# Layer 0's linear attention: value and output weights multiplied once on the chip, and the context product feeding the queries directly

## What was changed

By the order in which products may be taken, k (x Wv) Wo is k (x (Wv Wo)). The first turn transposes Wv on TensorE, multiplies it by Wo, and copies the product to where Wv's columns stood beside Wq. Each turn's values are then already multiplied by Wo, so one product of keys and values gives what the scaling by the keys' sums takes: the second product (L770) and the copy of the transposed context by ScalarE are gone in all four turns. In the first turn, queries and values of both sequences now follow the keys of both; Wo's load is issued before a wait, not behind it. On VectorE the scaling now precedes the masking of the keys.

```diff
--- before.py
+++ after.py
@@ -308,7 +308,9 @@
         qmax, qsum = sb2("qmax", [P, TB]), sb2("qsum", [P, TB])
         krec, qrec = sb2("krec", [P, DT]), sb2("qrec", [P, TB])
         v_lin, kN = [[x[:, 0, k, :].rearrange("p (t d) -> p t d", t=TB) for x in probsT] for k in range(2)]
-        qT, ctxT, kvo = sb2("qT", [P, DT * S]), sb2("ctxT", [P, DT, D]), sb2("kvo", [P, DT, D])
+        qT, kvo = sb2("qT", [P, DT * S]), sb2("kvo", [P, DT, D])
+
+        wv, wvT = sb("wv", [P, DT, D]), sb("wvT", [P, DT, D])
         src = [x[:, :, :].rearrange("p t (a s) -> p (t a) s", s=S) for x in g["patch"]]
         mask_row, mask_col = [x[:, 2, :] for x in rows], sb2("mask_col", [P, TB])
         mask_bias = sb2("mask_bias", [P, S], BF16)
@@ -350,7 +352,7 @@
         kexp, qexp, vlin_r = sig("kexp", DT), sig("qexp", TB), sig("vlin_r", TB)
         kN_psum, kN_r = sig("kN_psum", 1), sig("kN_r", 1)
         qT_psum, qT_r = sig("qT_psum", 1), sig("qT_r", 1)
-        ctx_psum, ctx_r = sig("ctx_psum", 1), sig("ctx_r", 1)
+        wvT_psum, wvT_r, wvo_psum, wvo_r = sem("wvT_psum"), sem("wvT_r"), sem("wvo_psum"), sem("wvo_r")
         rec_r, kvo_psum, kvo_r = own("rec_r", 3), sig("kvo_psum", 1), sig("kvo_r", DT)
         lin_psum, xb1 = sig("lin_psum", 1), sig("x_plus_lin_bias", 1)
         x1 = own("x1_ready", TB)
@@ -416,10 +418,10 @@
             sp.dma_start(k_w[:, :, :], a["L0_attn_Wk"].rearrange(KT, p=P)).then_inc(s_key, 16)
             sp.dma_start(qv_w[:, :, 0:D], a["L0_attn_Wq"].rearrange(KT, p=P)).then_inc(s_qv, 16)
+            sp.dma_start(lin_out_w[:, :, :], a["L0_attn_Wo"].rearrange(KT, p=P)).then_inc(s_lin, 16)
             sp.wait_ge(s_qv, 32)
             for out, src_ap in bias_loads[0:1]:
                 sp.dma_start(out, src_ap).then_inc(s_bias, 16)
-            sp.dma_start(lin_out_w[:, :, :], a["L0_attn_Wo"].rearrange(KT, p=P)).then_inc(s_lin, 16)
             load_src(0, 0)
             for out, src_ap in const_loads[0:1]:
                 sp.dma_start(out, src_ap).then_inc(s_const, 16)
@@ -567,7 +569,7 @@
         def _(act):
             act.dma_start(identf[:, :], a["c_ident"]).then_inc(s_ident, 16)
             act.dma_start(x_all[:, TB:2 * TB, :], x_tiles[:, TB:2 * TB, :]).then_inc(s_x[1], 16)
-            act.dma_start(qv_w[:, :, D:2 * D], a["L0_attn_Wv"].rearrange(KT, p=P)).then_inc(s_qv, 16)
+            act.dma_start(wv[:, :, :], a["L0_attn_Wv"].rearrange(KT, p=P)).then_inc(s_qv, 16)
             act.wait_ge(s_ident, 16)
             act.activation(identb[:, :], identf[:, :], ACT.Copy).then_inc(s_cast, 1)
@@ -590,6 +592,9 @@
                 B, last = [(i, 0), (i, 1)], [(i - 1, 0), (i - 1, 1)]
                 for b in B:
                     evac(xnT[b[1]][:, :], bank[b[1]][0][:, :], [N1["xt"](b)], N1["xts"].sem)
+                if first_turn:
+                    evac(wvT[:, :, :].rearrange("p j i -> p (j i)"), bank[1][2][:, :], [(wvT_psum, 1)], wvT_r)
+                    evac(qv_w[:, :, D:2 * D], bank[1][3][:, :].rearrange("p (c d) -> p c d", c=DT), [(wvo_psum, 1)], wvo_r)
                 for b in B:
                     h = b[1]
                     if not first_turn:
@@ -611,8 +616,6 @@
                         top_exps(b)
                 for b in B:
                     evac(qT[b[1]][:, :], bank[b[1]][0][:, :], [qT_psum(b)], qT_r.sem)
-                for b in B:
-                    evac(ctxT[b[1]][:, :, :].rearrange("p a c -> p (a c)"), bank[b[1]][2][:, :], [ctx_psum(b)], ctx_r.sem)
                 for b in B:
                     evac(xnT[b[1]][:, :], bank[b[1]][2][:, :], [N2["xt"](b)], N2["xts"].sem)
@@ -701,32 +704,52 @@
                     pe.wait_ge(*N1["xn"](b))
                     transpose_rows(pe, bank[b[1]][0], xn[b[1]], identf).then_inc(N1["xt"].sem, 1)
-                for b in B:
-
+                def keys(b):
                     h = b[1]
                     pe.wait_ge(*N1["xts"](b))
-                    if first_turn:
-                        pe.wait_ge(s_key, 16)
-                    else:
-
-                        pe.wait_ge(*N3["var"](last_pair[h]))
                     for c in range(DT):
                         for k in range(DT):
                             last = pe.matmul(bank[h][1][:, c * S:(c + 1) * S], k_w[:, k, c * P:(c + 1) * P],
                                              xnT[h][:, k * S:(k + 1) * S], start=(k == 0), stop=(k == DT - 1))
                     last.then_inc(key_psum.sem, 1)
-                    if first_turn:
-                        pe.wait_ge(s_qv, 32)
-                    if not first_turn:
-                        turn_routed(last_pair[h])
-
-                        pe.wait_ge(*(kraw_r if h else vb_r)(b))
+
+                def queries_values(b):
+                    h = b[1]
                     for t in range(TB):
                         for k in range(DT):
                             last = pe.matmul(bank[h][2 + t][:, :], xnT[h][:, k * S + t * P:k * S + (t + 1) * P],
                                              qv_w[:, k, :], start=(k == 0), stop=(k == DT - 1))
                         last.then_inc(qv_psum.sem, 1)
-                    if not first_turn:
+
+                if first_turn:
+                    pe.wait_ge(s_qv, 32)
+                    for j in range(DT):
+                        for c in range(DT):
+                            last = pe.transpose(bank[1][2][:, j * D + c * P:j * D + (c + 1) * P], wv[:, c, j * P:(j + 1) * P], identf[:, :])
+                    last.then_inc(wvT_psum, 1)
+                    pe.wait_ge(s_key, 16)
+                    keys(B[0])
+                    pe.wait_ge(wvT_r, 1)
+                    pe.wait_ge(s_lin, 16)
+                    for c in range(DT):
+                        for j in range(DT):
+                            last = pe.matmul(bank[1][3][:, c * D:(c + 1) * D], wvT[:, j, c * P:(c + 1) * P], lin_out_w[:, j, :],
+                                             start=(j == 0), stop=(j == DT - 1))
+                    last.then_inc(wvo_psum, 1)
+                    keys(B[1])
+                    pe.wait_ge(wvo_r, 1)
+                    for b in B:
+                        queries_values(b)
+                else:
+                    for b in B:
+
+                        h = b[1]
+                        pe.wait_ge(*N3["var"](last_pair[h]))
+                        keys(b)
+                        turn_routed(last_pair[h])
+
+                        pe.wait_ge(*(kraw_r if h else vb_r)(b))
+                        queries_values(b)
                         router_logits(last_pair[h])
                 for b in B:
@@ -749,27 +772,16 @@
                     h = b[1]
                     pe.wait_ge(*kN_r(b))
                     pe.wait_ge(*vlin_r(b))
-                    for e in range(DT):
+                    for d in range(DT):
                         for t in range(TB):
-                            last = pe.matmul(bank[h][2][:, e * D:(e + 1) * D], v_lin[h][:, t, e * P:(e + 1) * P], kN[h][:, t, :],
+                            last = pe.matmul(bank[h][3][:, d * D:(d + 1) * D], kN[h][:, t, d * P:(d + 1) * P], v_lin[h][:, t, :],
                                              start=(t == 0), stop=(t == TB - 1))
-                    last.then_inc(ctx_psum.sem, 1)
+                    last.then_inc(kvo_psum.sem, 1)
                 if not first_turn:
                     for b in B:
                         pe.wait_ge(*qT_r(b))
                         counts(last_pair[b[1]])
-                if first_turn:
-                    pe.wait_ge(s_lin, 16)
-                for b in B:
-
-                    h = b[1]
-                    pe.wait_ge(*ctx_r(b))
-                    for d in range(DT):
-                        for e in range(DT):
-                            last = pe.matmul(bank[h][3][:, d * D:(d + 1) * D], ctxT[h][:, e, d * P:(d + 1) * P], lin_out_w[:, e, :],
-                                             start=(e == 0), stop=(e == DT - 1))
-                    last.then_inc(kvo_psum.sem, 1)
                 for b in B:
                     h = b[1]
                     pe.wait_ge(*kvo_r(b))
@@ -1031,15 +1043,15 @@
                     dve.wait_ge(*rec_r(b, 2))
                     dve.tensor_scalar(qrec[h][:, :], qrec[h][:, :], 0.25 / D, None, ALU.mult).then_inc(rec_r.sem, 1)
-                if not first_turn:
-                    for b in B:
-                        masked_keys(b)
                 for b in B:
                     h = b[1]
                     dve.wait_ge(*kvo_psum(b))
                     for d in range(DT):
                         dve.tensor_scalar(kvo[h][:, d, :], bank[h][3][:, d * D:(d + 1) * D], krec[h][:, d:d + 1], None,
                                           ALU.mult).then_inc(kvo_r.sem, 1)
+                if not first_turn:
+                    for b in B:
+                        masked_keys(b)
                 if not first_turn:
                     for b in last_pair:
                         slots_taken(b)
```

## The computation

```python
q = softmax(einsum('bni,io->bno', x, Wq), axis=-1)
k = softmax(einsum('bni,io->bno', x, Wk), axis=-2)
v = einsum('bni,io->bno', x, Wv)
ctx = einsum('bnd,bne->bde', k, v) * scale
y = einsum('bnd,bde->bne', q, ctx) / D_OUT
return einsum('bnd,de->bne', y, Wo) + bo
# x = x + _L0_attn_ref(_layernorm(x), ...); then cross attention, experts, layer 1
```

## Baseline

| what | value |
|---|---|
| time, median of 3 runs | 1100.46 us (1096.51 to 1106.0) |
| the profiled execution: time, span | 1105.13 us, 1103.3 us |
| busy share of the span | PE 83%, PEld 64%, DVE 69%, ACT 42%, POOL 18% |
| mean granted TensorE clock | 0.911 |
| PE busy in 0 to 33 us, 112 to 135, 203 to 225, 294 to 317 | 25.59, 22.30, 21.19, 21.90 us |

### Profiler output for the unedited kernel

How to read it: one execution, slowest core, us unless ns; L and a number is a source line. 1 busy time by engine, 2 the same in 40 slices (tenths; PEclk the granted TensorE clock), 3 DMA queues, 4 the chain that set the end, 5 groups by cost and what they waited for, 6 DMA issues and landing times. The chain is left out here.

```text
span 1103.3 us, 21559 instructions
## 1 busy us (share of the span) xinstructions
PE 912.7 (83%) x8056; PEld 707.8 (64%) x8056; DVE 758.4 (69%) x2889; ACT 465.4 (42%) x1270; POOL 196.3 (18%) x262
## 2 busy tenths in 40 slices
PE   7989988988977649999937778978789786998788
PEld 5867767766765527667724556857577665866567
DVE  3577687687777541431437995789868997679955
ACT  3053343334324223412303662656644664556635
POOL 3202040131231131100032202040020402110020
PEclk9989999998996759999978898997999898997999
DMA  7340010030000244654320000010000100000000
GB/s 275 114 171 20 13 52 25 1 124 21 1 6 8 54 136 148 195 173 160 98 61 22 21 2 1 1 59 3 1 1 20 40 3 1 1 20 2 2 1 20
DMA packets 42312, 57.32 MB, mean 52 GB/s; under 512 B 7202, under 2 KB 35409, under 8 KB 41952
## 3 DMA queue, kind: packets, MB, share of 16 engines
q1 hardware_dynamic: 36272, 40.67, 11.4%
q0 software_dynamic: 5248, 14.69, 4.2%
q10 hardware_dynamic: 688, 0.59, 0.2%
HBM read 45.97 MB, written 11.53 MB: 52 GB/s over the span
## 5 line engine op out<-in xcount | busy, mean ns | idle before, releaser
L1884 PE MATMUL bank<-xnT_b,l_expert_w 128*128 128x256 f32 x512 | 114.7, 381 | 3.7 <-ACT xnT_b L1620 3.7
L1884 PEld LDWEIGHTS bank<-xnT_b,l_expert_w 128*128 128x128 f32 x512 | 95.8, 190 | 16.9 <-ACT xnT_b L1620 4.7
L1836 PE MATMUL bank<-identf,kept 128*128 128x128 f32 x384 | 70.5, 334 | 29.5 <-DVE kept L2010 29.2
L624 ACT ACTIVATE probs<-bank,nmax 128x256 f32<-128x256 f32 x128 | 59.6, 474 | 80.5 <-DVE nmax L1089 80.5
L1657 ACT ACTIVATE exps<-bank,nmax_b 128x256 f32<-128x256 f32 (+7 forms) x256 | 76.1, 383 | 32.4 <-DVE shared L1997 32.3
L1836 PEld LDWEIGHTS bank<-identf,kept 128*128 128x128 f32 x384 | 54.1, 171 | 43.3 <-DVE kept L2010 42.7
L1326 PE MATMUL bank<-rowsT,w 128*128 128x320 f32 x256 | 75.4, 456 | 0.0
L2010 DVE SCALAR_TENSOR_TENSOR kept<-bank,top,exps 128x256 f32<-128x256 f32 (+7 forms) x256 | 73.0, 349 | 2.8 <-ACT exps L1657 2.8
L1997 DVE MATCH_REPLACE8 shared<-top,bank 128x256 f32<-128x256 f32 (+7 forms) x256 | 73.8, 294 | 0.0
L1290 ACT ACTIVATE hid<-bank,b 128x320 f32<-128x320 f32 x64 | 33.8, 527 | 93.7 <-PE bank L1326 93.7
L1620 ACT ACTIVATE shared<-bank 128x512 f32<-128x512 f32 x96 | 56.4, 597 | 39.3 <-PE bank L1836 38.7
(11 more groups left out here) (243 smaller groups left out, 1999.2 us busy)
## 6 DMA issues: line engine op xcount, KB each, us to landing
w<-in_L_ffn_w SPq DMA_DIRECT2D x16, 1024.0 KB, 8.3
patch<-in_ctxT SPq DMA_DIRECT2D x8, 512.0 KB, 3.5
patch<-in_ctx POOLq DMA_DIRECT2D x8, 512.0 KB, 5.4
slots<-zeros POOLq DMA_DIRECT2D x8, 320.0 KB, 8.9
l_expert_w<-in_L_ffn_expert_wT SPq DMA_DIRECT2D x1, 2048.0 KB, 10.1
rows<-slots SPq DMA_DIRECT2D x8, 256.0 KB, 3.7
expert_rows<-outr SPq DMA_DIRECT2D x8, 256.0 KB, 2.3
y_dram<-y SPq DMA_DIRECT2D x8, 256.0 KB, 2.2
```

Of the source, the lines that this page charges most:

```text
L624: act.activation(probs[h][:, j, :], bank[h][j // 2][:, (j % 2) * S:(j % 2 + 1) * S], ACT.Exp, bias=nmax[h][:, ch, j:j + 1], scale=XD ** -0 ...
L1836: last = pe.transpose(bank[h][q][:, n * P:(n + 1) * P], kept[h][:, o:o + P], identf[:, :])
L1884: last = pe.matmul(bank[h][e % 3][:, o * S:(o + 1) * S], g["expert_w"][:, k, e * D + o * P:e * D + (o + 1) * P], xnT[h][:, k * S:(k + 1) * ...
```

## On the chip

New time over old: 0.9902, so faster.

| | before | after |
|---|---|---|
| time, median of 20 runs each | 1104.89 us (1096.51 to 1109.19) | 1093.36 us (1088.07 to 1100.02) |
| ratio | | 0.9902, 95% interval 0.988 to 0.9924 |
| profiled execution: time, span | 1105.13 us, 1103.3 us | 1096.66 us, 1094.8 us |
| PE busy, PEld busy | 912.7 us, 707.8 us | 902.2 us, 698.5 us |
| DVE busy, ACT busy | 758.4 us, 465.4 us | 758.9 us, 461.0 us |

The change makes the kernel 0.98% faster, 10.8 us by the ratio (0.0098 of 1104.89), with an interval of 8.4 to 13.3 us.

A forecast was written before the change was run, and what follows sets the result against it. It took the nearly gapless TensorE and VectorE line in the linear attention as the bound; 2.9 us per turn, 8.7 for turns two to four, plus 0.5 in the first, about 9 us, gave 1091.5 us, range 1084 to 1099.

The forecast's parts named there:

- the two outcomes: Whole kernel's time: within 1% (chance 0.60) or faster by over 1% (chance 0.36).
- The main cause: Linear attention, turns two to four: without the 3.70 us product with Wo, the queries' product starts about 3.4 us sooner.
- TensorE's time is the cost: Linear attention: TensorE has hardly a gap, so the 3.70 us product with Wo stands on the line.
- The hand-off to ScalarE and back, the strongest rival: Between context product and scaling: the hand-off was the cost, not TensorE's time; tested in follow-ups, no chance given.
- 2.9 us of 3.4 would be kept, because VectorE becomes the limit: Fourth turn: last add to x near 310.5 us instead of 313.4, as masked keys (1.29 us) stand behind the scaling.
- the first turn would save 0.5 us: First turn: transposes (about 1.0 us) and Wo product (1.89) added, 3.62 us product and copy's wait lost; 0.5 saved.
- The stall that could have made it slower: First turn's head: Wo's earlier load or ScalarE's two copies stall it over 10 us, giving about 1102 us.
- The sum: Whole kernel: 8.7 us for turns two to four and 0.5 for the first, about 9 us, 0.8%.
- the clock could take some of it back: Denser stretch: a fall of the granted clock makes the gain smaller; no size given.

## Review

### Why the prediction was right

The forecast was 1091.5 us, 9 us less than the 1100.46 known then, by 0.8%; measured were 1093.36 us against 1104.89, 0.98% less, or 10.8 us. That the absolute time came within 1.9 us is partly luck: the median known then was 4.4 us below that of twenty runs, and the larger saving made up for part of this. The saving is the fair measure, and it was forecast 1.8 us too small. By its interval (0.76 to 1.2%) it lies across the border between the two outcomes that were given chances of 0.60 (within 1%) and 0.36 (faster by more). The main cause is the one that was forecast: in every turn the second product, 3.70 us for two sequences, stood on TensorE in the line from the context product to the add to x, with no gap around it. Taken away, the stretch from the context product to the cross attention's query product fell from 16.8 to 13.5 us in each of turns two to four and from 25.4 to 22.0 in the first.

- **That TensorE's time is the cost.** Shown for turns two to four. With matmuls of the product's shape in its place there, whose result nobody reads, and no copy, the stretch was 16.7 to 16.8 us again and the time 0.9991 of the kernel before (0.9961 to 1.0021), where the change alone, run beside it, has 0.9904. The hand-off to ScalarE and back, the strongest rival, is worth 0.4 us in each of these turns and nothing in the first: with the copy put back and the product left out, the stretches were 13.9 and 22.0 us. (VectorE scaled faster there, from SBUF; without that it would be near 0.7 us by estimate.) The forecast also took the copy for a part of the line. It was hardly one: before the change the context product ended at 305.25 us and the product with Wo began at 305.34, with only the small count products between, so the copy of one sequence lay under the other sequence's product.
- **That 2.9 us of 3.4 would be kept, because VectorE becomes the limit.** Nearly. The queries' product came 3.5 us sooner and the last add to x 3.27. From the start of the context product to the end of the last add 9.0 us were forecast (310.5 - 301.53) and 8.61 measured. The forecast added VectorE's steps up at full length; in the trace a step often starts 0.08 us before the one ahead of it ends, and three such places, 0.24 us, are most of the difference. VectorE is the limit by a hair: with the masking of the keys put back ahead of the scaling, where it stood before, VectorE waited 0.85 us for TensorE, and the stretch was 13.3 to 13.4 us, hardly shorter.
- **That the first turn would save 0.5 us.** This is the term that was sized worst. The forecast set about 1.0 us for the transposes and 1.89 for the product with Wo against the removed product of 3.62 us. Behind the context product 3.4 us were saved, as in the other turns. The context product itself started at 23.6 and 22.4 us in two profiles of the kernel before, and at 24.9, 25.2, 25.4, 24.8 and 25.3 in five of kernels with the change: 2.1 us later on average. The transposes and the new product take 0.85 and 1.73 us, 2.58 together; the other 0.5 came back because less of the first turn's key and query products ran at the lower of TensorE's two speeds, at which every run begins (the last section has the numbers). Whether the new work or chance moved that is not shown, with a scatter of 1.2 us between the two profiles of one kernel. So about 1.3 us are saved, by profiles alone: no run put the first turn's product back, and the new order of its queries and values and the earlier load of Wo were not tried apart. The stall that could have made it slower did not come. TensorE had no gap in the head up to 24.1 us, so Wo's load kept it from nothing. The second of ScalarE's two new copies did hold the first exponentials to 14.73 us, 1.45 us after their maxima were ready, but TensorE had other work meanwhile.
- **The sum.** 3 times 3.3 and 1.3 are 11.2 us, against 10.8 measured (8.4 to 13.3). The forecast of 9 was short by 0.4 us in each of turns two to four and by 0.8 us in the first turn.
- **That the clock could take some of it back.** In the first profile after the change it did: 3.4 us in the first turn's cross attention, at a granted clock of 0.89 instead of 0.93. A second profile of the same kernel took 70.5 us there instead of 75.5, at 0.95, and lost time in the next two turns. From one turn's query product of the cross attention to the next turn's context product runs a stretch that holds no instruction of the change; there are three of them. They took 222.5 to 223.1 us together in four profiles of kernels without the second product, and 218.9 to 221.3 in four with it in place. That may be a cost of the denser line of near 2.7 us, or scatter. The two profiled executions of the changed kernel were 3.3 and 3.1 us slower than the medians of their runs, and a steady cost of 2.7 us would leave 8.5 of the 11.2 us, at the lower end of the measured 8.4 to 13.3. That speaks for scatter, but it was not settled.

### What to carry to other kernels

Where an engine runs a line of work without gaps, what a removed step is worth is its time on that engine, up to the point where the next engine's own list is full; the hand-offs beside it can be nearly free if a second piece of work lies under them. Two fixed factors can be multiplied once at the head: here 2.1 us there, on average, bought 3.3 to 3.4 us in each of four turns. Compare two traces piece by piece between instructions that both have: here the stretches of the line repeated to 0.1 us, while the head moved by 1.2 us and pieces that the change does not touch by up to 5 us, with the clock.

### What the runs showed of the hardware

TensorE's clock moves more time between equal runs than this change moves within a piece. The stretch behind the first turn's query product took 70.5 to 75.5 us in two profiles of one kernel, at granted clocks of 0.95 and 0.89. Twenty runs of the changed kernel ranged from 1088.07 us at a mean granted clock of 0.916 to 1100.02 us at 0.905.

At the start TensorE runs at its lower level, though the granted clock reads 1.00 there. In the profile of the kernel before, 11 to 12 us, which lie inside the first key product, with the granted clock third from the right:

```profile
11.00:12.00 1.00, 1.00 (x3) 0.80 (x3) 0.00 (x0) 0.00 (x0) 0.89 (x2) 1.00 0.82 274
```

The first key product took 3.53 us there (12.50 - 8.97, from its start to that of the product behind it), and the second sequence's took 1.73 us (17.90 - 16.17): the first ran at half the speed, 1.2 GHz instead of 2.4. TensorE had begun at 7.15 us and was busy since. The moment of the rise was not tied to the program's start: in two profiles of the kernel before that product took 3.53 and 2.62 us, and in five with the new head 2.43 to 2.97. The Trainium skill's page "TensorE: Matmul & The Clock Gate", section "What's actually happening", says that the chip's watch on activity is free-running and does not begin anew with a kernel, so that the transition comes at a varying point; the two profiles of one kernel, with 3.53 and 2.62 us, agree.

VectorE scaled 128x256 f32 in 479 ns (median) from PSUM in the kernel before, and in 350 ns where the copy put back had brought the numbers to SBUF:

```profile
L1041 DVE TENSOR_SCALAR kvo<-bank,krec x16: 473/479/485, 28.9 to 309.5; 128x256 f32<-128x256 f32 x16
L1053 DVE TENSOR_SCALAR kvo<-kvo,krec x16: 344/350/355, 27.9 to 302.5; 128x256 f32<-128x256 f32 x16
```

The last two scalings of a turn are 0.26 us shorter for that, so the copy that cost 0.4 us a turn would, by estimate, have cost near 0.7 with scalings as slow as from PSUM. The Trainium skill's page "VectorE: DVE Perf Modes", section "Why PSUM operands drop a tier", says that an f32 operand in PSUM keeps such an instruction out of the faster mode; the 129 ns between the two agree in direction.
